# Two late stages of a four-part graph network: the order of the Sage passes' steps inside a turn, and resident rows and records in the last pass

### What does this kernel compute?

```python
def _sage_conv(h, src, dst, Ws, Wn, b):
    n = h.shape[0]
    msg = h[src]
    summed = jax.ops.segment_sum(msg, dst, num_segments=n)
    deg = jax.ops.segment_sum(jnp.ones(src.shape, h.dtype), dst, num_segments=n)
    neigh = summed / jnp.maximum(deg, 1.0)[:, None]
    return h @ Ws.T + neigh @ Wn.T + b
...
h = jax.nn.silu(edge_len_emb @ W_mlp1 * (1.0 / 4.0))
w = h @ W_mlp2 * (1.0 / 8.0)
w0, w1, w2, w3 = (w[:, :32], w[:, 32:64], w[:, 64:96], w[:, 96:128])
g0 = f0[i]
g1 = f1[i]
m0a = w0 * g0 * sh0
m0b = w3 * (g1 * sh1[:, None, :]).sum(-1) * INV_SQRT3
m1a = w1[:, :, None] * g0[:, :, None] * sh1[:, None, :]
m1b = w2[:, :, None] * g1 * sh0[:, :, None]
me = jnp.concatenate([m0a, m0b, m1a.reshape(E, 96), m1b.reshape(E, 96)], axis=-1)
n = jax.ops.segment_sum(me, j, num_segments=N) * (1.0 / np.sqrt(NUM_NEIGHBORS))
...
res0 = sc0 + alpha * out0
res1 = sc1 + alpha[:, :, None] * out1
```

### What was edited?

- `run_in` now sorts an engine's steps in a turn by a fourth entry, the place, where a step has one (0 where not; the sort keeps the old order among equals). Only the steps of `SageSlots` in layers 0 and 1 and of `PlainEnd` have places.
- `PlainEnd`: the turning of z and the two products are separate steps, with lags 2 and 3. The turned block has two PSUM banks and the second product one, where it was the other way round. The turning is a transpose instead of a matmul with the identity. The sum of squares of the base is accumulated by four ScalarE instructions instead of one ScalarE instruction and one VectorE reduction. `own` and `base` have lag 4 instead of 3.
- `SageSlots`: `keep` has lag 4 instead of 3, the stores have smaller lags, and in layer 2 the base has four buffers instead of two.
- `PathSlots`: the gathered rows of all 49 groups have their own place in the tile that held the shares of the Sage passes; the gathers wait for the gathers of two groups before, not for the messages of four groups before. The 20 used words of every record are loaded at the start of the pass with four DMAs (before: one DMA of 64 KB for each group), VectorE waits for all of them and then copies each group's part. The scatter of a group comes 12 groups after its gather on GpSimd, before 8. The output buffer still holds four groups.

```diff
+def in_turn(streams):
+
+    return sorted([s for steps in streams for s in steps], key=lambda s: s[3] if len(s) > 3 else 0)
...
-            times(pe, [x for s in streams for x in s.tensor(pe)], self.KG)
+            times(pe, in_turn(s.tensor(pe) for s in streams), self.KG)
...
-        return ([(load, 0)] + ([(load_n1, 1), (store_base, 9), (store, 9)] if self.last else [(store_turned, 6), (store, 8)]) +
...
+        return ([(load, 0)] + ([(load_n1, 1), (store_base, 8), (store, 8)] if self.last else [(store_turned, 5), (store, 6)]) +
...
-        return [(own, 2), (rows, 4), (turn, 1)]
+        return [(turn, 1, kn.KG, 1), (rows, 4, kn.KG, 4), (own, 2, kn.KG, 3)]
...
-        return [(keep_rows, 5), (keep, 3)]
+        return [(keep, 4, kn.KG, 0), (keep_rows, 5, kn.KG, 1)]
...
-        return [(run_sums, 2), (add_own, 3), (means, 2)]
+        return [(add_own, 3, kn.KG, 3), (run_sums, 2, kn.KG, 4), (means, 2, kn.KG, 5)]
...
-        self.G = q.sb("G", [P, 4, KT, D])
-        self.rec = q.sb("rec", [P, 4, KT, REC])
+        self.G = kn.shareb[:, :].rearrange("p (c w) -> p c w", w=D)
+        self.rec, self.recs = q.sb("rec", [P, 4, KT, REC]), q.sb("records", [P, kn.K, PATH])
...
+        for j in range(2):
+            part = slice(j * kn.K // 4, (j + 1) * kn.K // 4)
+            sp.dma_start(self.recs[:, part, :], kn.rec_d.rearrange("(c e) w -> e c w", e=P)[:, part, R_SH:R_SH + PATH]).then_inc(self.lin, 16)
...
-
-        def load(b):
-            done(sp, self.mm, b, 4)
-            rows = kn.rec_d.rearrange("(b k e) w -> b e k w", k=KT, e=P)[bass.ds(b.n, 1)].rearrange("b e k w -> (b e) k w")
-            sp.dma_start(self.rec[:, b.s4], rows).then_inc(self.lin[b.s4], 16)
 
...
-        return [(load, 0), (load_base, 3)]
+        return [(load_base, 3)]
...
-        LATE = 8
+        LATE = 12
...
-            if g >= 4:
-                pool.wait_ge(self.mm, g - 3)
+            if g >= 2:
+                pool.wait_ge(self.gin[(g - 2) % 4], ((g - 2) // 4 + 1) * 16 * KT)
...
-                pool.indirect_dma_start(self.G[:, g % 4, k, :], None, kn.f, bass.IndirectOffsetOnAxis(kn.idx[:, c:c + 1], 0),
+                pool.indirect_dma_start(self.G[:, c, :], None, kn.f, bass.IndirectOffsetOnAxis(kn.idx[:, c:c + 1], 0),
...
+        for j in range(2, 4):
+            part = slice(j * kn.K // 4, (j + 1) * kn.K // 4)
+            act.dma_start(self.recs[:, part, :], kn.rec_d.rearrange("(c e) w -> e c w", e=P)[:, part, R_SH:R_SH + PATH]).then_inc(self.lin, 16)
...
+        v.wait_ge(self.zeroed, 1)
+        v.wait_ge(self.lin, 4 * 16)
+
+        def pick(b):
+            done(v, self.lr, b, 4)
+            done(v, self.mm, b, 4)
+            v.tensor_copy(self.rec[:, b.s4, :, 0:PATH], self.recs[:, bass.ds(b.n * KT, KT), :]).then_inc(self.rp, 1)
 
...
-            v.tensor_tensor(self.msg[:, b.s2, :, 0, :], self.G[:, b.s4], self.U[:, b.s2], ALU.mult)
+            v.tensor_tensor(self.msg[:, b.s2, :, 0, :], self.G[:, bass.ds(b.n * KT, KT), :], self.U[:, b.s2], ALU.mult)
...
+        return [(run_sums, 5), (alpha, 6), (scale, 8), (mix, 6), (norm, 8), (products, 3), (scalars, 3), (dots, 3), (messages, 3), (pick, 0)]
...
-        self.p2 = [q.ps(f"pe_p_2{j}") for j in range(2)]
-        self.pzr, self.p1 = (q.ps(f"pe_p_{name}") for name in ("zr", "1"))
+        self.pzr = [q.ps(f"pe_p_zr{j}") for j in range(2)]
+        self.p1, self.p2 = (q.ps(f"pe_p_{name}") for name in ("1", "2"))
...
-        return [(s, lag, self.n) for s, lag in ((load, 0), (store_features, 6), (store_out, 6))]
+        return [(s, lag, self.n) for s, lag in ((load, 0), (store_features, 5), (store_out, 6))]
...
+        def turn(b):
+            landed(pe, self.zin, b)
+            done(pe, self.on_squares_z, b, 2)
+            done(pe, self.on_based, b, 2)
+            for k in range(KT):
+                mm = pe.transpose(self.pzr[b.s2][:, k * P:(k + 1) * P], self.zT[:, b.s4, k * P:(k + 1) * P], kn.ident[:, :])
+            mm.then_inc(self.on_turned, 1)
...
-            done(pe, self.on_squares_z, b, 1)
-            done(pe, self.on_based, b, 1)
-            done(pe, self.on_features, b, 2)
-            for k in range(KT):
-                zT, o = self.zT[:, b.s4, k * P:(k + 1) * P], slice(k * D, (k + 1) * D)
-                pe.matmul(self.pzr[:, o], zT, kn.ident[:, :], start=True, stop=True)
-                pe.matmul(self.p1[:, o], zT, kn.Wl[:, 0:D], start=True, stop=True)
-                mm = pe.matmul(self.p2[b.s2][:, o], zT, kn.Wl[:, D:2 * D], start=True, stop=True)
+            done(pe, self.on_own, b, 1)
+            done(pe, self.on_features, b, 1)
+            for bank, w in ((self.p1, 0), (self.p2, D)):
+                for k in range(KT):
+                    mm = pe.matmul(bank[:, k * D:(k + 1) * D], self.zT[:, b.s4, k * P:(k + 1) * P], kn.Wl[:, w:w + D], start=True, stop=True)
...
-        return [(products, 2, self.n)]
+        return [(turn, 2, self.n, 2), (products, 3, self.n, 5)]
...
-            done(act, self.on_products, b)
+            done(act, self.on_turned, b)
...
-            done(act, self.on_sums_b, b, 1)
-            act.activation(self.sqb[:, :, :], self.base[:, b.s2], ACT.Square, scale=D ** -0.5).then_inc(self.on_squares_b, 1)
+            done(act, self.on_total_b, b, 4)
+            done(act, self.on_squares_b, b, 1)
+            for k in range(KT):
+                last = act.activation(self.sqb[:, k, :], self.base[:, b.s2, k, :], ACT.Square, scale=D ** -0.5, accum_out=self.ssb[:, b.s4, k:k + 1])
+            last.then_inc(self.on_squares_b, 1)
...
-        return [(s, lag, self.n) for s, lag in ((deviation_o, 5), (square_z, 3), (deviation_z, 3), (square_b, 4), (features, 4))]
+        return [(s, lag, self.n, place) for s, lag, place in ((features, 4, 2), (deviation_o, 5, 3), (square_z, 3, 4), (deviation_z, 3, 5), (square_b, 4, 6))]
...
-        def sums_b(b):
-            done(v, self.on_squares_b, b)
-            done(v, self.on_total_b, b, 4)
-            v.tensor_reduce(self.ssb[:, b.s4, :], self.sqb[:, :, :], AX_X, ALU.add).then_inc(self.on_sums_b, 1)
...
-        return [(s, lag, self.n) for s, lag in ((scale_o, 5), (result, 5), (own, 3), (base, 3), (scale_z, 3), (attr, 3), (eps_z, 3), (sums_b, 4), (total_b, 4))]
+        return [(s, lag, self.n, place) for s, lag, place in ((own, 4, 1), (base, 4, 2), (scale_o, 5, 6), (result, 5, 7), (scale_z, 3, 8), (attr, 3, 9), (eps_z, 3, 10), (total_b, 4, 11))]
```

More of the change, by code:

```diff
@@ L28 @@
 REC = 32
+PATH = 20
 R_DST, R_SRC, R_TYPE, R_SH, R_LEN, R_TE = 0, 1, 2, 4, 8, 24
@@ L448, in _ @@
         def _(sp):
-            times(sp, [x for s in streams for x in s.sync(sp)], self.KG)
+            times(sp, in_turn(s.sync(sp) for s in streams), self.KG)
             for s in streams:
@@ L465, in _ @@
         def _(act):
-            times(act, [x for s in reversed(streams) for x in s.scalar(act)], self.KG)
+            times(act, in_turn(s.scalar(act) for s in reversed(streams)), self.KG)
         @block.vector
         def _(v):
-            times(v, [x for s in streams for x in s.vector(v)], self.KG)
+            times(v, in_turn(s.vector(v) for s in streams), self.KG)
             for s in streams:
@@ L1791, in __init__ @@
             self.nz = q.sb("nz", [P, 2, KT, D])
-            self.base = q.sb("base", [P, 2, KT, D])
+            self.base = q.sb("base", [P, 4, KT, D])
             self.sd, self.rr, self.na = (q.sb(n, [P, 4, KT]) for n in ("sd", "rr", "na"))
@@ L1795, in __init__ @@
             self.nin = q.sems("n1_in", 4)
-            self.bstored = q.sems("base_stored", 2)
+            self.bstored = q.sems("base_stored", 4)
             self.zo, self.sq, self.ssm, self.sdm, self.rrd, self.nar, self.yr, self.nzk, self.bm = (
@@ L1827, in store_base @@
             done(sp, self.bm, b)
-            sp.dma_start(kn.slot_at(kn.based, 0, b.n), self.base[:, b.s2]).then_inc(self.bstored[b.s2], 16)
-        return ([(load, 0)] + ([(load_n1, 1), (store_base, 9), (store, 9)] if self.last else [(store_turned, 6), (store, 8)]) +
+            sp.dma_start(kn.slot_at(kn.based, 0, b.n), self.base[:, b.s4]).then_inc(self.bstored[b.s4], 16)
+        return ([(load, 0)] + ([(load_n1, 1), (store_base, 8), (store, 8)] if self.last else [(store_turned, 5), (store, 6)]) +
                 ([] if l else [(load_shares, 0)]))
@@ L1983, in base @@
             done(v, self.nzk, b)
-            if not isinstance(b.n, int) or b.n >= 2:
-                v.wait_ge(self.bstored[b.s2], (b.i * 2 + b.m // 2) * 16)
+            landed(v, self.bstored, b, 4)
             for k in range(KT):
-                last = v.scalar_tensor_tensor(self.base[:, b.s2, k, :], self.pr[:, 0, k * D:(k + 1) * D], self.na[:, b.s4, k:k + 1], self.nz[:, b.s2, k, :], ALU.mult, ALU.add)
+                last = v.scalar_tensor_tensor(self.base[:, b.s4, k, :], self.pr[:, 0, k * D:(k + 1) * D], self.na[:, b.s4, k:k + 1], self.nz[:, b.s2, k, :], ALU.mult, ALU.add)
             last.then_inc(self.bm, 1)
@@ L2018, in __init__ @@
```

(55 more changed lines are left out.)

### What does the profiler show before the change?

How to read it: one execution, slowest core, us unless ns; L and a number is a source line. 1 busy time by engine, 2 the same in 40 slices (tenths; PEclk the granted TensorE clock), 3 DMA queues, 4 the chain that set the end, 5 groups by cost and what they waited for, 6 DMA issues and landing times. The chain is left out here.

```text
span 6061.0 us, 103820 instructions
## 1 busy us (share of the span) xinstructions
PE 4008.9 (66%) x23459; PEld 3300.7 (54%) x23459; DVE 3904.0 (64%) x10980; ACT 3259.9 (54%) x11181; POOL 2906.0 (48%) x2759
## 2 busy tenths in 40 slices
PE   5553899267556837683768776776666666777776
PEld 5443788265345526552655554555555655656665
DVE  2673899388468828773656676875665665555565
ACT  2123788278557828782435454775444444445554
POOL 0456655305502550452017676653444444554777
PEclk8896999599878969895556676787888887888777
DMA  9994998258545845783444455455775665553222
GB/s 165 253 289 168 378 321 258 82 156 261 188 122 178 279 134 150 215 269 97 119 123 134 140 180 166 160 172 180 234 229 190 202 205 172 167 160 88 65 72 62
DMA packets 926258, 1088.38 MB, mean 180 GB/s; under 512 B 204297, under 2 KB 566779, under 8 KB 925092
## 3 DMA queue, kind: packets, MB, share of 16 engines
q1 hardware_dynamic: 784132, 905.40, 45.8%
q0 software_dynamic: 90944, 180.06, 11.4%
q10 hardware_dynamic: 50980, 0.81, 1.1%
HBM read 523.59 MB, written 566.24 MB: 180 GB/s over the span
## 5 line engine op out<-in xcount | busy, mean ns | idle before, releaser
L2290 POOL DMA_INDIRECT H<-gat_rows,src_i x784 | 800.5, 1021 | 1186.8 <-POOLq L78 633.6
L1845 POOL DMA_INDIRECT s_G<-sage_rows,src_i x588 | 631.3, 1074 | 707.6 <-PE s_t L1855 377.5
L1627 POOL DMA_INDIRECT r_G<-rel_rows,idx x392 | 446.1, 1138 | 226.6 <-issue 131.6
L2479 PE MATMUL p_M<-Wg,p_hT 128*128 128x132 f32 x2352 | 339.4, 288 | 59.4 <-DVE p_res L2536 45.0
L2876 ACT ACTIVATE s_pe_sqz<-s_pe_p_zr 128x128 f32<-128x128 f32 x392 | 103.2, 278 | 502.0 <-PE s_pe_p L2863 502.0
L1638 PE MATMUL r_t<-r_oh,relv 8*128 8x512 f32 x294 | 231.0, 875 | 186.1 <-DMA r_G<-rel_rows,idx 71.9
L2479 PEld LDWEIGHTS p_M<-Wg,p_hT 128*128 128x128 f32 x2352 | 293.2, 193 | 108.4 <-issue 90.9
L2536 DVE SCALAR_TENSOR_TENSOR p_res<-p_M,p_rr,cg 128x132 f32<-128x132 f32 x1176 | 334.6, 348 | 3.8 <-PE p_M L2479 2.7
L1539 DVE TENSOR_TENSOR_SCAN r_agT<-same_run,r_agT,r_mT 128x512 f32<-128x512 f32 (+1 forms) x144 | 184.6, 1282 | 228.4 <-ACT r_mT L1672 226.8
L1296 PE MATMUL d_S<-ones,d_sqT 128*128 128x1 f32 x1568 | 246.6, 278 | 125.2 <-DVE d_ve L1383 125.1
L1539 DVE TENSOR_TENSOR_SCAN s_agT<-same_run,s_agT,s_t 128x512 f32<-128x512 f32 (+1 forms) x144 | 183.1, 1271 | 224.9 <-PE s_t L1855 224.8
(11 more groups left out here) (457 smaller groups left out, 13225.5 us busy)
## 6 DMA issues: line engine op xcount, KB each, us to landing
gat_rows<-p_res SPq DMA_DIRECT2D x294, 264.0 KB
sage_rows<-p_pl_s SPq DMA_DIRECT2D x294, 256.0 KB
gat_rows<-x_row SPq DMA_DIRECT2D x98, 536.0 KB
gat_rows<-d_res SPq DMA_DIRECT2D x147, 264.0 KB
d_hs<-gat_rows SPq DMA_DIRECT2D x147, 256.0 KB
s_hT<-sage_slots_t SPq DMA_DIRECT2D x147, 256.0 KB
slot_rows<-H SPq DMA_DIRECT2D x49, 544.0 KB, 11.6
x_x<-in_x SPq DMA_DIRECT2D x98, 256.0 KB
```

The costliest lines, as they stand in the source:

```text
L1627: pool.indirect_dma_start(self.G[:, g % 4, k, :], None, table, bass.IndirectOffsetOnAxis(index[:, c:c + 1], 0), bounds_check=bound, oob_is ...
L1845: pool.indirect_dma_start(self.G[:, g % 4, k, :], None, kn.st[self.l], bass.IndirectOffsetOnAxis(kn.idx[:, c:c + 1], 0), bounds_check=boun ...
L2290: pool.indirect_dma_start(kn.H[:, c, 0:width], None, table, bass.IndirectOffsetOnAxis(index[:, c:c + 1], 0), bounds_check=bound, oob_is_er ...
L2479: mm = pe.matmul(self.pM[self.bank(b, j)][:, k // 2, (k % 2) * TW:(k % 2 + 1) * TW], self.hT[l][:, b.s2, k * P:(k + 1) * P], kn.Wg[:, l, : ...
```

### How long did it take before?

| | |
|---|---|
| time, median of 3 (lowest to highest) | 6054.52 us (6040.03 to 6058.91) |
| the profiled execution's own time; its span | 6062.8 us; 6061.0 us |
| PE, PEld, DVE, ACT, POOL busy | 66%, 54%, 64%, 54%, 48% of the span |
| Sage gathers (s0, s1, s2) | 588, first at 4176.3 us, last at 5443.0 us |
| Sage gathers' idle time until TensorE turned an older group | 377.5 us |
| chain that ended last | GpSimd 6% of the span: scatter 3%, tp's gather 3% |
| DMA queue q1 (all plain DMAs) | 784,132 packets, 905.40 MB, 45.8% of 16 engines' span |
| DMA queue q10 (packets of 16 bytes) | 50,980 packets, 0.81 MB, 1.1% |

### Faster or slower?

Run time went down by 6.2%.

The kernel after took 5683.98 us (median of 8 runs, 5675.86 to 5687.47), the kernel before beside it 6056.72 us (8 runs). The ratio is 0.9385, 95% interval 0.9373 to 0.9398: 373 us faster. The forecast was 5910 us with a range down to 5825, so the measured time lies well outside it.

The account below looks back on a forecast made before the run. It took a ring of waits between ScalarE and TensorE to bound s0 and s1, and GpSimd the path pass. Sum: 6054.5 - 170 (s0, s1) + 25 (path pass), s2 unchanged, about 5910 us, range 5825 to 5985.

Parts of the forecast that it names:

- the order of the steps in the first two Sage passes: s0 and s1: the change breaks the ring between ScalarE and TensorE; TensorE's 2.8 us wait per turn goes.
- the new turn's length: s0 and s1: turns should end near 7.5 us in s0 and 7.1 in s1, 1.6 and 2.6 us less.
- TensorE's work: s0 and s1: what is left of a turn is its work, 6.2 us for TensorE.
- The DMA engines' busy share: s0: the DMA engines stand at 6.6 us a turn (0.73 of 9.1), so s0 should end near 7.5 us.
- Every step's input comes from the turn before: s0 and s1: after the change no step needs input from its own turn, so TensorE's 2.8 us wait goes.
- filling, draining and slower landings: s0 and s1: these take some 35 us back from about 205 us, leaving a gain of 170.
- The 9.7 us read for s1 before: s1 of the kernel before: turn length read from TensorE's 785 instructions in 200 us, at 38 a turn.
- nothing of note: Third Sage pass (s2): no notable change in time was expected.
- a loss forecast at 25 us: Last (path) pass: 25 us charged for waiting on the records before the first scatter, the later drain included.
- resident rows gain nothing in the sum: Last pass: GpSimd fills 542 of 561 us with the same 392 instructions, so resident rows save at most 11 us.
- The records' loading: Last pass: 25,088 records in 80-byte packets need 33 to 89 us on 16 engines before VectorE may start.
- The drain: Last pass: the later drain was included in the 25 us charge, with no size of its own.

### Why was the forecast wrong?

The direction was right, in the sum and pass by pass where one was given; the size was less than half. The forecast was a gain of 145 us (170 in the first two Sage passes s0 and s1, nothing in the third, 25 lost in the last), and the time fell by 373. The two traces, whose spans differ by 379 us, show 280.7 us in the first two passes and 109.5 in the third, with 11.0 lost in the last.

**The main cause, the order of the steps in the first two Sage passes: right in mechanism.** The kernel before was bound by a ring: TensorE's plain products, then ScalarE's plain steps with its Sage steps behind them, then TensorE's Sage products, which waited 269.5 us in 94 turns. With ScalarE's two Sage steps put first in the kernel before, and nothing else changed, s0 and s1 fell from 919.2 to 711.4 us, 208 of the 280.7 us that the whole change took there; with the sorting taken out of the kernel after they rose to 1153.3 us and the kernel to 6200.9.

**The step that failed there: the new turn's length, 7.5 and 7.1 us, measured 6.0 in both.** Two terms of it were mis-sized, one assumption was not so, and the sum had a charge beside it that was too high.
- TensorE's work was carried over as 6.2 us a turn. That was the work at the clock of the kernel before (0.85 to 0.88); the 2.8 us of idle in each turn had kept the clock low. Filling that idle with useless transposes in the kernel before raised the granted clock to 1.00 and took 98.5 us off the two passes. After, TensorE is busy 79 us in 100, which is 4.8 us a turn. How much of the 208 us is the clock's is not separated.
- The DMA engines' busy share was used as a floor (0.73 of 9.1 us, 6.6 us). After, the share in s0 reads 1.01 at 349 GB/s with turns of 6.0 us, below that floor, and s1 with 0.93 and 304 GB/s has the same turn. A floor that s0 alone had would have made s0 longer than s1.
- "Every step's input comes from the turn before" did not hold. TensorE's turning of z still waits in each turn for VectorE's `base` of the same turn, 1.2 us, and with TensorE's 4.8 us of work that is the 6.0 us. With the turning as a matmul again, TensorE's longer work made the turn 0.27 us longer.
- 35 us were charged to filling, draining and slower landings. Turns 3.04 us shorter (9.09 to 6.05), 49 in each pass, are 298 us; 280.7 came, so about 17 us went back. GpSimd's wait at the end of each pass even got shorter, from 56 to 43 us.

The 9.7 us read for s1 before was an error the other way: the window reached into the pass's drain, and the turn was 9.1 us as in s0.

**The third Sage pass, "nothing of note": a term put at nothing, measured 109.5 us, as large a miss as the 111 us of the first two passes together.** The diff named the two things that matter, buffers and the lag of the stores, but the forecast rested on no row of that pass. Its waits show VectorE waiting 158.4 us in 41 turns for the base's store. The kernel before with four base buffers alone took 5955.1 us (6057.7 beside it), with the stores one turn earlier alone 5949.4 us; the pass took 299.5 and 299.6 us for 405.2. The store was not slow (3.0 us to land), it was issued late, in SyncE's list behind a load that waits for VectorE's last step.

**The last pass: a loss forecast at 25 us, about 16 measured.** That GpSimd fills it and that resident rows gain nothing in the sum held: with the old pass put back in the kernel after, it took 549.2 us for 571.3, and over all traces 553.4 for 569.1 in the mean. The records' loading was overrated: VectorE could start 24 us after the loads' issue (5109.6 to 5133.8), not 33 to 89. Even so the first scatter waited 7.8 us. The drain was underrated: the scatters are twelve groups behind, but the output buffer holds four, so VectorE cannot use the distance. When the gathers end, its last step is still to come for 11 groups (7 with the old pass), and GpSimd waited there for 15.0 of its 22.8 us. That the distance and the buffer are the reason is read from the traces; no run changes them alone. The resident rows gave back 8.4 us of waits for messages, and 2.1 us of waiting for finished rows were there before. Net of these some 12 us of waiting are explained; the other few us are less than the 12 us by which traces of the same pass differ.

What was not taken apart: the last 47 us of s0 and s1 (280.7 less 207.8 less 26 for the transposes, if these parts add up). They are left for the lags, the second bank for z, the four squares and the rest of the new order (TensorE's and VectorE's steps, and ScalarE's features first) together.

### What carries over to other kernels?

In a software pipeline, an engine's list order is a dependency: put first in a turn what another engine waits for in that turn, and follow each ring over the engines with their lags before believing any sum of work. The list of the engine that issues the DMAs is such a list too; a store that is ready waits behind a load that is not. And read the waits of every pass that a diff touches, in each pass by itself: the half-line on four base buffers for two was by itself worth 103 us in the kernel before, more than a quarter of the whole.

### What was not expected of the hardware?

- Useless work on TensorE made the kernel 101 us faster (16 transposes in each turn, granted clock 0.87 to 1.00).
- The busy share alone does not tell the clock: TensorE was busy 68 us in 100 in s0 before at a granted clock of 0.87 to 0.88, and 72 to 75 in 100 in the middle of the last pass at 0.72 to 0.75, before and after. (A lower clock also lengthens the same work: TensorE's stretch from the Sage products to the last plain product took 5.9 us at 0.85 to 0.88 and 4.25 us at 1.00. So the share is no measure of the work done.)
- The DMA engines' share read 1.01 to 1.02 over 100 us with 350 GB/s in s0 after, with the same turn as s1 at 0.93 to 0.95. It sums the packets' times, and these can overlap: while the records landed (5109.5 to 5134 us), three queues read 59.7, 53.0 and 22.4% of 16 engines' time, 135% together.
- 25,088 packets of 80 bytes, spread over two queues, were there 24 us after the loads' issue, beside GpSimd's gathers. With 16 engines at it that makes 15 ns of one engine a packet (24.2 us times 16 over 25,088), less than the 21 ns that the forecast took as its lower bound.
